# One transformer layer: causal zeros by selects on GpSimd, maxima masked on TensorE and reduced by whole banks, GpSimd's step in pieces

## The chip, the cores and the metric

The kernel runs on one core of one Trainium2 chip. The metric is the device time of one execution in microseconds (us). PE is TensorE, the matmul engine; DVE is VectorE, ACT ScalarE, POOL GpSimd, and SP is SyncE, which here only issues DMAs. Each engine has its own list of instructions, and they meet at semaphores.

## The reference, cut to what matters

```python
scores = jnp.where(causal, -jnp.inf, jnp.einsum('bhtd,bhsd->bhts', q, k) * scale)
attn = jax.nn.softmax(scores, axis=-1)                    # 8 batches, T = 512, 16 heads of 16
seq_out = jnp.einsum('bhts,bhsd->bhtd', attn, v)
...                                                       # lines of token pairs (exterior products), norms
M_cumsum = jnp.cumsum(outer * decay_inv, axis=2)          # memory: 6x6 outer products over the positions
score_M = jnp.sum(rd_M * rd, axis=-1)                     # and their scores
out = (seq_out + gated * mem_val) @ out_w.T + out_b
x = layernorm(x + out)                                    # then the router: two of four experts for a token
x = layernorm(x + ffn(x))
```

## The kernel before

The eight batches go through steps 0 to 9, one behind another. Step i does three things at once: the queries, keys and row maxima of batch i, the scores, exponentials, values and memory of batch i-1, and the output projection, LayerNorm and routing of batch i-2. So steps 0 and 1 lack the last part, step 8 has no maxima, step 9 has the last part alone. Steps 2 to 5 are two rounds of a loop on the engines; the others stand written out. After step 9, from about 725 us on, come the FFN's 37 tiles and the last LayerNorm.

What an engine does in a step and in which order is one list of stages for all engines, `stages_of_a_step()`: fourteen groups, in which scores (40 pieces), maxima (40 pieces) and other stages alternate. Values n stand in group n + 2, two groups after their scores. Each engine runs through the list and takes the stages that it has. The stage `maxima_rows` near the end holds PE's two transposes of the maxima and ACT's copies into `max_row`; SP then sends `max_row` into the queries of the next step's scores as an extra row, for which scores piece 0 waits. GpSimd did not use the list: its step was one function in a fixed order.

Scores: the transposed scores of a piece (keys on partitions, queries along the bank; one 512-column bank in PSUM) are made with two kinds of matmuls, L1051 for the product and L1053, which adds a large negative number above the diagonal of a 128x128 block. ACT (L905) takes the exponential of the whole bank. PE waits for the exponentials at `values` (L1071). Score pieces alternate between two banks.

Maxima: the same products with queries on partitions (L1092), three banks in turn, and VectorE (L1447) adds the mask `mask_ts` and takes the maximum over a head's part of a bank in one custom instruction, which stores the maximum by a second one. `memory` (L1119, L1121 on PE, L1482 and L1485 on VectorE) is done in six parts.

GpSimd: `split_x` (L643), the exterior products (L727 to L735), a wait for VectorE's norms, `own` (L739) and the outer products (L745 to L754), two additions of biases (L762, L769), then a wait for the routing and eight indirect DMAs (L777), which scatter 128 rows each from `res` to their slots in DRAM, and at last the load of the residual rows of a later batch (L702).

## Time and profile before

| what | us |
|---|---|
| median of 3 runs (lowest, highest) | 1165.84 (1162.18, 1169.4) |
| profiled execution: time, span | 1164.12, 1162.5 |
| PE busy, share of the span | 975.2, 84% |
| DVE busy | 842.3, 72% |
| ACT busy | 492.6, 42% |
| POOL busy | 427.3, 37% |

The span is that of the instructions, and the execution takes 1.6 us more. PE's weight loads run beside its matmuls. A busy PE is not one at its peak, since matmuls are pipelined and their ends are modelled; the mean granted clock was 0.921 of full speed.

### The profile page before, as it was taken

To read this page: it belongs to the slowest core of one execution; us is meant where nothing else is said; L and a number is where in the kernel's file an instruction comes from. 1 tells how busy PE (TensorE), PEld (TensorE's weight loads), DVE (VectorE), ACT (ScalarE), POOL (GpSimd) and SP (SyncE) were. 2 spreads that over 40 slices of the span, in tenths; PEclk is the share of its full clock that TensorE was granted. 3 is DMA by queue.
4 is the path that set the end of the run, shared out by engine and by line. 5 is a ranking of instruction groups with operands and counts; after the bars stand their busy time and mean duration, and the time that the engine had idled before them with its cause. 6 is when DMAs were issued, how large, how long until landed. Compare 5 with 4: busy or idle time off the path is not lost.

```text
span 1162.5 us, 28133 instructions
## 1 busy us (share of the span) xinstructions
PE 975.2 (84%) x8044; PEld 705.3 (61%) x8045; DVE 842.3 (72%) x3016; ACT 492.6 (42%) x1031; POOL 427.3 (37%) x374
## 2 busy tenths in 40 slices
PE   3689998788878987988888775899999999999940
PEld 1244656446546545655465453699899899899830
DVE  3647789487487685886883897577777777777737
ACT  3155454444443552544445553333343333333414
POOL 8206254164074262352543733033233233233231
PEclk8689999899799988989989897899999999999985
DMA  5832102203203213013014231132332232232247
GB/s 162 182 120 72 39 20 92 75 19 111 59 19 120 66 32 117 20 61 105 1 38 182 110 110 55 39 48 48 52 46 50 49 47 50 47 49 49 47 85 245
DMA packets 70123, 85.30 MB, mean 73 GB/s; under 512 B 18505, under 2 KB 61001, under 8 KB 69001
## 3 DMA queue, kind: packets, MB, share of 16 engines
q1 hardware_dynamic: 55728, 62.29, 18.0%
q0 software_dynamic: 14304, 21.90, 10.0%
q8 instruction: 45, 0.74, 0.3%
q14 instruction: 46, 0.37, 0.1%
HBM read 48.13 MB, written 35.91 MB: 72 GB/s over the span
## 4 chain that ended last, share of the span: by engine, by line
PE 67%; DVE 12%; issue 6%; DMA 5%; SPq 4%; ACT 3%; POOL 2%; another core or an unknown queue 1%; DVEq 0%; ACTq 0%; POOLq 0%
PE st L1230 8%; PE sm L1230 8%; PE pv L1241 7%; PE sm L1241 7%; PE ms L1011 6%; PE st L1051 5%; PE sm L1092 5%; PE pv L1071 4%; PE ms L990 3%; PE ms L1119 2%; PE ms L1147 2%; PE st L1053 2%; PE ms L1121 2%; DMA arena_a<-max_row 2%; PE ms L1218 1%
## 5 line engine op out<-in xcount | busy, mean ns | idle before, releaser
L905 ACT ACTIVATE arena_b<-st 128x512 f32<-128x512 f32 x320 | 187.1, 597 | 209.7 <-PE st L1053 167.0
L1447 DVE CUSTOM_DVE_ANT_0 junk<-sm,mask_ts 128x512 bf16<-128x512 f32 (+3 forms) x512 | 223.0, 486 | 63.8 <-PE sm L1092 59.7
L802 POOL DMA_INDIRECT sums<-arena_b x70 | 111.0, 1585 | 291.3 <-DVE arena_b L1703 253.4
L1051 PE MATMUL st<-arena_a 128*128 128x384 f16 (+3 forms) x512 | 140.7, 318 | 39.5 <-issue 28.7
L1092 PE MATMUL sm<-arena_a 128*128 128x512 f16 (+3 forms) x512 | 126.1, 323 | 47.6 <-DVE maxes L1447 35.0
L1683 DVE TENSOR_TENSOR arena_b<-arena_b 128x256 f16<-128x256 f32 x280 | 119.7, 428 | 9.6
L1051 PEld LDWEIGHTS st<-arena_a 128*128 128x128 f16 x512 | 52.1, 102 | 112.5 <-issue 58.8
L1681 DVE CAST arena_b<-arena_b 128x256 f16<-128x256 f32 x280 | 87.1, 311 | 41.5 <-ACT arena_b L965 39.6
L1230 PE MATMUL st<-arena_b,arena_a 128*128 128x256 f16 x840 | 115.5, 275 | 1.8 <-DVE arena_b L1657 1.8
L1241 PE MATMUL pv<-arena_a,arena_b 128*128 x864 | 116.7, 273 | 0.0
L965 ACT ACTIVATE arena_b<-st,arena_b 128x256 f32<-128x256 f32 x140 | 66.2, 473 | 116.9 <-PE st L1230 105.8
L777 POOL DMA_INDIRECT slots<-res,slot_i x64 | 64.7, 1010 | 137.7 <-DVE slot_i L1437 120.7
L1230 PE MATMUL sm<-arena_b,arena_a 128*128 128x256 f16 x840 | 115.3, 274 | 0.0
L965 ACT ACTIVATE arena_b<-sm,arena_b 128x256 f32<-128x256 f32 x140 | 66.3, 473 | 115.4 <-PE sm L1230 82.7
L1241 PE MATMUL sm<-arena_a,arena_b 128*128 x816 | 111.3, 273 | 0.0
L1053 PE MATMUL st<-mask_st,ident_b 128*128 128x128 bf16 x512 | 100.1, 228 | 0.0
L1071 PE MATMUL pv<-arena_b 128*32 128x512 f32 (+3 forms) x1024 | 97.2, 481 | 0.9 <-ACT arena_b L905 0.8
L1092 PEld LDWEIGHTS sm<-arena_a 128*128 128x128 f16 x512 | 44.3, 102 | 85.3 <-DVE maxes L1447 57.6
L1241 PEld LDWEIGHTS pv<-arena_a,arena_b 128*128 128x128 f16 x864 | 84.5, 98 | 9.8
L1230 PEld LDWEIGHTS st<-arena_b,arena_a 128*128 x840 | 82.4, 98 | 12.2 <-issue 2.5
L1230 PEld LDWEIGHTS sm<-arena_b,arena_a 128*128 x840 | 82.7, 98 | 10.2
L1241 PEld LDWEIGHTS sm<-arena_a,arena_b 128*128 128x128 f16 x816 | 79.8, 98 | 9.2
(247 smaller groups left out, 1701.7 us busy)
## 6 DMA issues: line engine op xcount, KB each, us to landing
arena_b<-slots SPq DMA_DIRECT2D x37, 260.0 KB
arena_a<-w SPq DMA_DIRECT2D x5, 1024.0 KB, 8.8
arena_b<-x_tr SPq DMA_DIRECT2D x8, 512.0 KB, 3.6
q_rows<-arena_b SPq DMA_DIRECT2D x32, 128.0 KB
k_rows<-arena_b SPq DMA_DIRECT2D x32, 128.0 KB
arena_a<-q_rows SPq DMA_DIRECT2D x32, 128.0 KB
arena_a<-k_rows SPq DMA_DIRECT2D x32, 128.0 KB
res<-x_tok POOLq DMA_DIRECT2D x8, 512.0 KB, 5.7
```

What stands on the lines that cost most here:

```text
L802: pool.indirect_dma_start(sums, bass.IndirectOffsetOnAxis(ap=token_now[:, 1 - par, m:m + 1], axis=0), y_out[1 - par][:, m, :], None, compu ...
L905: act.activation(probs[:, q, :], st_ps[piece % 2][:, :], ACT.Exp, scale=SCORE_SCALE).then_inc(exp_done, 1)
L965: act.activation(g_32[:, hc % 4, :], u_bank(hc)[:, 0:ROWS], ACT.Gelu, bias=b1_now[:, par, hc:hc + 1], scale=1.0 / W_SCALE).then_inc(gelu_d ...
L1051: pe.matmul(out[:, at:at + width], ks[:, h % 2, h // 2, s * P:(s + 1) * P], qs[:, h // 2, s * P:T], start=m == 0, stop=False, skip_group_c ...
L1053: last = pe.matmul(out[:, at:at + P], ident_b[:, :], mask_st[:, :], start=False, stop=True, skip_group_check=True)
L1071: last = pe.matmul(out[32 * hl:32 * hl + 32, s * P:T], v_aug[:, s, 4 * g + hl, :], probs[:, slot, col:col + width], start=cls == 0, stop=c ...
L1092: last = pe.matmul(sm_ps[piece % 3][:, at:at + width], qs[:, j, tile * P:(tile + 1) * P], ks[:, p, j, 0:width], start=m == 0, stop=True, s ...
L1230: last = pe.matmul(u_bank(hc)[:, 0:ROWS], w_by_expert[:, up_expert, at:at + P], xs[par][:, kc, :], start=kc == 0 and n == 0, stop=kc == KC ...
L1241: last = pe.matmul(y_ps[1 - par][:, m * D:(m + 1) * D], gs[1 - par][:, hc, m * P:(m + 1) * P], w_by_expert[:, down_expert, at + lo * CHUNK ...
L1447: last = dve.tensor_tensor_reduce(junk[:, piece % 3, at:at + width], sm_ps[piece % 3][:, at:at + width], mask_ts[:, T - width:T], 1.0, NEG ...
L1681: dve.tensor_copy(g_hi[par][:, hc, :], g_32[:, hc % 4, :]).then_inc(ghi_done, 1)
L1683: dve.tensor_tensor(g_lo[par][:, hc, :], g_32[:, hc % 4, :], g_hi[par][:, hc, :], ALU.subtract).then_inc(hid_done, 1)
```

## The change

The 512 matmuls of L1053 go. The exponentials of the diagonal blocks are made unmasked, and GpSimd writes zeros where a key comes after the query: `mask(n)`, one select of four blocks of 128x128 (two selects for one class of three). PE's `values` wait for it instead of ACT. In the maxima, PE adds the mask behind the products of a piece, with one matmul of 128 or 256 columns, and VectorE takes the maximum of each 128 columns of the bank with one `tensor_reduce`; the maxima of blocks are put together into rows by four small instructions in the stage `maxima_rows`, which PE's transposes wait for. GpSimd's step becomes stages of the list: twelve masks, nine pieces of `exterior`, nine of `own`, the two additions, and the eight scatters behind mask 11. The residual rows are loaded by SP, at the end of its step, behind a wait for the scatters.

```diff
@@ -81,6 +81,23 @@
             lists = [x for x in lists if x]
     for h in range(H):
         order.insert(order.index(("maxima", h + 22)) + 1, ("flip", h))
+
+    def after(stage, *more):
+        at = order.index(stage) + 1
+        order[at:at] = more
+
+    for n in range(12):
+        last = (4, 8, 10)[n % 3] + 10 * (n // 3) - 1
+        after(("scores", last), ("mask", n))
+    after(("lines_in", 3), ("exterior", 0), ("exterior", 1))
+    for n in range(2, 9):
+        after(("scores", 8 + n), ("exterior", n))
+    after(("mask", 4), ("own", 0))
+    for n in range(1, 9):
+        after(("scores", 18 + n), ("own", n))
+    after(("mask", 9), ("value_bias", 0))
+    after(("mask", 10), ("row_bias", 0))
+    after(("mask", 11), *(("scatter", n) for n in range(2 * C)))
     return order
 
 
...
@@ -582,6 +602,13 @@
                         sp.dma_start(q_st[par][64 * p + 48:64 * p + 49, :, :].rearrange("o j (c t) -> o (j c) t", t=P), max_row[:, p, :]).then_inc(mrow_in, 16)
                     if before_end(i, 1):
                         rows_from_dram(i + 1, 1 - par, 1)
+                if ab:
+                    if t:
+                        sp.wait_ge(x1_out_s, n_of(16 * (i - 1)))
+                        sp.wait_ge(x1t_ready, n_of(4 * (i - 1)))
+                        sp.wait_ge(scattered, n_of(128 * (i - 1)))
+                        n_of.stand(i)
+                    load_residual(i, par)
 
             sp.wait_ge(xlo_done, 1)
             load_x(1)
...
+                def mask(n):
+
+                    g, cls = n // 3, n % 3
+                    pool.wait_ge(exp_done, n_of(40 * b + 10 * g + (4, 8, 10)[cls]))
+                    n_of.stand(i)
+                    if cls < 2:
+                        diagonals = [probs[:, 4 * cls:4 * cls + 4, at:at + P] for at in ((0,), (0, 3 * P))[cls]]
+                    else:
+                        diagonals = [probs[:, 8:10, :].rearrange("p q (m t) -> p (q m) t", m=2)[:, :, 0:P]]
+                    for diagonal in diagonals:
+                        last = pool.affine_select(out=diagonal, in_=diagonal, compare_op=ALU.is_ge, fill=0.0, base=0,
+                                                  pattern=[[0, 4], [1, P]], channel_multiplier=-1)
+                    last.then_inc(masked, 1)
+
...
+                def own(n):
+
+                    if n == 0:
+                        pool.wait_ge(ninv_done, n_of(b + 1))
+                        if not later(i, 2):
+                            pool.wait_ge(fill_out, 16 * (E + 1))
+                        pool.tensor_tensor(t2[:, 0, :, :], lines[:, 0, :, :], ninv[:, 0, :].unsqueeze(2).broadcast_to([P, H * C, NL]),
...
-                    pool.wait_ge(routed, n_of(i - 1))
-                    n_of.stand(i)
-                    for k in range(2):
-                        for n in range(C):
-                            pool.indirect_dma_start(slots, bass.IndirectOffsetOnAxis(ap=slot_i[:, par, k, n:n + 1], axis=0),
-                                                    res[:, n, :], None).then_inc(scattered, 16)
-                    if ab:
-
-                        pool.wait_ge(x1_out_s, n_of(16 * (i - 1)))
-                        pool.wait_ge(x1t_ready, n_of(4 * (i - 1)))
-                        pool.wait_ge(scattered, n_of(128 * (i - 1)))
+
+                def scatter(n):
+                    if n == 0:
+                        pool.wait_ge(routed, n_of(i - 1))
                         n_of.stand(i)
-                        load_residual(i, par)
+                    pool.indirect_dma_start(slots, bass.IndirectOffsetOnAxis(ap=slot_i[:, par, n // C, n % C:n % C + 1], axis=0),
+                                            res_of[par][:, n % C, :], None).then_inc(scattered, 16)
+
+                run({"split": split_next, "mask": mask, "exterior": exterior, "own": own, "value_bias": value_bias, "row_bias": row_bias,
+                     "scatter": scatter}, i, ab, c, t)
...
@@ -1048,15 +1084,14 @@
                         blocks = [(4 * g + 2 * q - 16, 2, 0), (4 * g + 2 * q - 15, 2, 2 * P)]
                     for m, (h, s, at) in enumerate(blocks):
                         width = T - s * P
-                        pe.matmul(out[:, at:at + width], ks[:, h % 2, h // 2, s * P:(s + 1) * P], qs[:, h // 2, s * P:T],
-                                  start=m == 0, stop=False, skip_group_check=True)
-                        last = pe.matmul(out[:, at:at + P], ident_b[:, :], mask_st[:, :], start=False, stop=True, skip_group_check=True)
+                        last = pe.matmul(out[:, at:at + width], ks[:, h % 2, h // 2, s * P:(s + 1) * P], qs[:, h // 2, s * P:T],
+                                         start=m == 0, stop=True, skip_group_check=True)
                     last.then_inc(st_ready, 1)
 
                 def values(n):
 
                     b, g, cls = i - 1, n // 3, n % 3
-                    pe.wait_ge(exp_done, n_of(40 * b + 10 * g + (4, 8, 10)[cls]))
+                    pe.wait_ge(masked, n_of(12 * b + n + 1))
                     if n == 0:
                         pe.wait_ge(v_done, n_of(4 * b + 4))
                         if not later(i, 2):
@@ -1078,7 +1113,8 @@
                     if piece == 0:
                         pe.wait_ge(rows_in[0], n_of(16 * N_ROWS_IN * (i + 1)))
                         if not later(i, 1):
-                            pe.wait_ge(masks_set, 2)
+                            pe.wait_ge(masks_set, 1)
...
@@ -1087,11 +1123,18 @@
                         pe.wait_ge(sm_read, n_of(40 * i + piece - 2))
                     elif piece and later(i, 1):
                         pe.wait_ge(mrow_done, n_of(2 * i - 2 + piece))
+                    out = sm_ps[piece % 3]
                     for m, (p, tile, at) in enumerate(maxima_blocks[piece % 5]):
                         width = (tile + 1) * P
-                        last = pe.matmul(sm_ps[piece % 3][:, at:at + width], qs[:, j, tile * P:(tile + 1) * P], ks[:, p, j, 0:width],
-                                         start=m == 0, stop=True, skip_group_check=True)
-                    last.then_inc(sm_ready, 1)
+                        pe.matmul(out[:, at:at + width], qs[:, j, tile * P:(tile + 1) * P], ks[:, p, j, 0:width],
+                                  start=m == 0, stop=False, skip_group_check=True)
+                    if piece % 5 < 2:
+                        pe.matmul(out[:, 3 * P:4 * P], mask_st[:, :], ident_b[:, :], start=False, stop=True, skip_group_check=True).then_inc(sm_ready, 1)
+                    else:
+                        both = out[:, 2 * P:4 * P].rearrange("p (m s) -> p m s", m=2) if piece % 5 < 4 else \
+                            out[:, :].rearrange("p (m n s) -> p m n s", m=2, n=2)[:, :, 1, :]
+                        pe.matmul(both, mask_st[:, :], ident_b[:, :].unsqueeze(1).broadcast_to([P, 2, P]),
+                                  start=False, stop=True, skip_group_check=True).then_inc(sm_ready, 1)
 
                 def flip_decays(h):
 
@@ -1102,7 +1145,7 @@
                     pe.matmul(st_ps[h % 2][:, 0:2 * P], flip, decay_t[:, h, :], start=True, stop=True).then_inc(flip_ready, 1)
 
                 def maxima_to_rows(_):
-                    pe.wait_ge(sm_read, n_of(40 * i + 40))
+                    pe.wait_ge(maxes_done, n_of(4 * i + 4))
                     for p in range(2):
                         pe.transpose(sm_ps[1 + p][0:32, 0:P], maxes[:, 32 * p:32 * p + 32], ident[:, :]).then_inc(mt_ready, 1)
 
@@ -1440,13 +1483,21 @@
                 def maxima(piece):
 
                     dve.wait_ge(sm_ready, n_of(40 * i + piece + 1))
-                    n_of.stand(i)
-                    for m, (p, tile, at) in enumerate(maxima_blocks[piece % 5]):
-                        width = (tile + 1) * P
-                        col = 32 * p + 4 * (piece // 5) + tile
-                        last = dve.tensor_tensor_reduce(junk[:, piece % 3, at:at + width], sm_ps[piece % 3][:, at:at + width], mask_ts[:, T - width:T],
-                                                        1.0, NEG, ALU.add, ALU.max, maxes[:, col:col + 1])
-                    last.then_inc(sm_read, 1)
+                    dve.tensor_reduce(maxes_of_blocks[:, piece // 5, piece % 5, :], sm_ps[piece % 3][:, :].rearrange("p (m s) -> p m s", s=P),
+                                      AX.X, ALU.max).then_inc(sm_read, 1)
+
+                def maxima_of_rows(_):
+
+                    dve.wait_ge(sm_read, n_of(40 * i + 40))
+                    if later(i, 1):
+                        dve.wait_ge(mt_ready, n_of(2 * i))
+                    by_tile = maxes[:, :].rearrange("p (a j n) -> p a j n", a=2, n=C)
+                    by_piece = maxes_of_blocks[:, :, :, :].rearrange("p j q m -> p q j m")
+                    halves = maxes_of_blocks[:, :, 4, :].rearrange("p j (a m) -> p a j m", a=2)
+                    dve.tensor_reduce(by_tile[:, :, :, 3], by_piece[:, 0:2, :, :], AX.X, ALU.max).then_inc(maxes_done, 1)
+                    dve.tensor_reduce(by_tile[:, :, :, 2], by_piece[:, 2:4, :, 0:3], AX.X, ALU.max).then_inc(maxes_done, 1)
+                    dve.tensor_reduce(by_tile[:, :, :, 1], halves, AX.X, ALU.max).then_inc(maxes_done, 1)
+                    dve.tensor_copy(by_tile[:, :, :, 0], by_piece[:, 2:4, :, 3]).then_inc(maxes_done, 1)
 
                 def norms(_):
                     b = i - 1
```

In what follows, the left name of an arrow is written and the right one read; `sm` are banks of maxima, `st` banks of scores, `ms` other banks, `res` the residual rows.

GpSimd, from the end of step 6 to the beginning of step 7, before:

```order
L762 TENSOR_TENSOR mv_odd<-mv_odd,mem_b 128x1024
L769 TENSOR_TENSOR res<-res,out_b 128x4x256
L777 DMA slots<-res,slot_i 17408x260 x8
L702 DMA res<-x_tok 128x4x256
L727 TENSOR_TENSOR t<-pts 128x128x3 x2
L727 TENSOR_TENSOR t<-pts 128x128x2 x2
L727 TENSOR_TENSOR t<-pts 128x128 x2
```

and after (L751 is a select of `mask`, L819 the scatters, L765 a piece of `exterior`):

```order
L751 AFFINE_SELECT arena_b<-arena_b 128x4x128 x4
L806 TENSOR_TENSOR mv_odd<-mv_odd,mem_b 128x1024
L751 AFFINE_SELECT arena_b<-arena_b 128x4x128 x2
L813 TENSOR_TENSOR res<-res,out_b 128x4x256
L751 AFFINE_SELECT arena_b<-arena_b 128x4x128
L819 DMA slots<-res,slot_i 17408x260 x8
L751 AFFINE_SELECT arena_b<-arena_b 128x4x128 x4
L765 TENSOR_TENSOR t<-pts 128x128x3 x2
L765 TENSOR_TENSOR t<-pts 128x128x2 x2
```

The scatters stood behind the additions and before the residual load and now stand behind the last mask, ahead of the next step's first masks.

VectorE at the last maxima of step 7, before:

```order
L1447 ISA junk,maxes<-sm,mask_ts 128x256
L1447 ISA maxes 128x1
L1447 ISA junk,maxes<-sm,mask_ts 128x256
L1447 ISA maxes 128x1
L1482 TENSOR_TENSOR mr<-ms,lines 128x432
L1485 TENSOR_REDUCE rdm<-mr 128x72
L1482 TENSOR_TENSOR mr<-ms,lines 128x144
L1485 TENSOR_REDUCE rdm<-mr 128x24
```

and after:

```order
L1486 TENSOR_REDUCE maxes_of_blocks<-sm 128x4 x2
L1533 TENSOR_TENSOR mr<-ms,lines 128x432
L1536 TENSOR_REDUCE rdm<-mr 128x72
L1497 TENSOR_REDUCE maxes<-maxes_of_blocks 128x16
L1498 TENSOR_REDUCE maxes<-maxes_of_blocks 128x16
L1499 TENSOR_REDUCE maxes<-maxes_of_blocks 128x16
L1500 COPY maxes<-maxes_of_blocks 128x16
L1533 TENSOR_TENSOR mr<-ms,lines 128x144
L1536 TENSOR_REDUCE rdm<-mr 128x24
```

The last two pieces are one reduce each, and four small instructions stand behind the memory's fifth part (L1533, L1536), ahead of its sixth.

PE at the transposes of the maxima (L1107, then L1150) in step 6, before:

```order
L1051 MATMUL st<-arena_a 128x128
L1053 MATMUL st<-mask_st,ident_b 128x128
L1051 MATMUL st<-arena_a 128x384
L1053 MATMUL st<-mask_st,ident_b 128x128
L1051 MATMUL st<-arena_a 128x128
L1053 MATMUL st<-mask_st,ident_b 128x128
L1107 MATMUL sm<-ident,maxes 32x128 x2
L1051 MATMUL st<-arena_a 128x256
L1053 MATMUL st<-mask_st,ident_b 128x128
L1051 MATMUL st<-arena_a 128x256
L1053 MATMUL st<-mask_st,ident_b 128x128
L1119 MATMUL ms<-outer,arena_a 128x144
```

and after (L1087 are products of scores, L1162 and L1164 the memory's):

```order
L1087 MATMUL st<-arena_a 128x384
L1087 MATMUL st<-arena_a 128x128
L1087 MATMUL st<-arena_a 128x384
L1087 MATMUL st<-arena_a 128x128
L1150 MATMUL sm<-ident,maxes 32x128 x2
L1087 MATMUL st<-arena_a 128x256 x2
L1162 MATMUL ms<-outer,arena_a 128x144
L1164 MATMUL ms<-outer,arena_a 128x108
```

The masks are gone from the scores. The transposes stand where they stood, with the last scores behind them, and wait for VectorE's four small instructions.

## Rows read from the trace of the kernel before

**Rows 1.** The page, part 4: the chain that ended last, by engine.
```profile
PE 67%; DVE 12%; issue 6%; DMA 5%; SPq 4%; ACT 3%; POOL 2%; another core or an unknown queue 1%; DVEq 0%; ACTq 0%; POOLq 0%
```

**Rows 2.** Windows by stage: us, then busy time of each engine (instructions), clock, DMA.
```profile
383.00:465.00 82.00, 69.43 (x551) 42.64 (x551) 60.71 (x228) 37.59 (x81) 34.75 (x30) 0.92 0.22 66
...
725.00:1162.00 437.00, 386.03 (x3504) 345.46 (x3504) 317.03 (x1117) 162.37 (x340) 115.33 (x78) 0.94 0.33 63
```

**Rows 3.** Timeline, end of step 1: start, us, engine, line, operation [idle before <-releaser].
```profile
131.22 0.38 PE L1107 MATMUL sm<-ident,maxes 128*32 128x128 f32 x2
131.40 0.60 DVE L1485 TENSOR_REDUCE rdm<-mr 128x72 f32<-128x432 f32 x1
...
134.22 0.60 ACT L905 ACTIVATE arena_b<-st 128x512 f32<-128x512 f32 x1 [1.26 <-PE st L1053]
...
135.55 0.39 PE L1051 MATMUL st<-arena_a 128*128 128x512 f16 x1
```

**Rows 4.** Timeline, end of step 5.
```profile
448.00 1.01 POOL L777 DMA_INDIRECT slots<-res,slot_i  x1 [14.62 <-DVE slot_i L1437]
...
451.90 0.39 PE L1107 MATMUL sm<-ident,maxes 128*32 128x128 f32 x2 [0.23 <-issue]
...
456.57 0.60 ACT L905 ACTIVATE arena_b<-st 128x512 f32<-128x512 f32 x1 [5.86 <-remote]
456.92 0.96 POOL L777 DMA_INDIRECT slots<-res,slot_i  x1 [0.30 <-issue]
...
457.22 0.39 PE L1051 MATMUL st<-arena_a 128*128 128x256 f16 x1 [4.92 <-issue]
...
465.09 0.39 PE L1051 MATMUL st<-arena_a 128*128 128x512 f16 x1 [1.33 <-DMA arena_a<-max_row]
```

**Rows 5.** Timeline of PE, ends of step 3 (dearest) and step 7 (cheapest).
```profile
285.70 0.39 PE L1107 MATMUL sm<-ident,maxes 128*32 128x128 f32 x2 [0.20 <-issue]
...
300.84 0.60 PE L1051 MATMUL st<-arena_a 128*128 128x512 f16 x1 [3.79 <-issue]
...
608.07 0.39 PE L1107 MATMUL sm<-ident,maxes 128*32 128x128 f32 x2
...
616.84 0.39 PE L1051 MATMUL st<-arena_a 128*128 128x512 f16 x1
```

**Rows 6.** Windows of ten us: step 1's end, step 5's and step 8's scatters.
```profile
128.00:138.00 10.00, 9.44 (x97) 5.95 (x96) 4.87 (x17) 5.75 (x12) 0.00 (x0) 1.00 0.21 62
...
449.00:459.00 10.00, 4.85 (x40) 3.87 (x43) 3.99 (x13) 1.79 (x3) 6.75 (x8) 0.86 0.29 107
...
673.00:683.00 10.00, 7.35 (x76) 4.81 (x74) 8.96 (x20) 6.09 (x11) 7.84 (x7) 1.00 0.65 220
```

**Rows 7.** Groups of instructions by shape: busy us, mean ns | idle before.
```profile
L1053 PE MATMUL st<-mask_st,ident_b 128*128 128x128 bf16 x512 | 100.1, 228 | 0.0
...
L1447 DVE CUSTOM_DVE_ANT_0 junk<-sm,mask_ts 128x512 bf16<-128x512 f32 x128 | 86.1, 687 | 34.0 <-PE sm L1092 31.3 <-DVE gated L1555 0.9
...
L1447 DVE CUSTOM_DVE_ANT_0 junk<-sm,mask_ts 128x256 bf16<-128x256 f32 x128 | 49.0, 420 | 10.2 <-PE sm L1092 9.8
...
L1485 DVE TENSOR_REDUCE rdm<-mr 128x72 f32<-128x432 f32 x40 | 24.1, 603 | 1.4
...
L1398 DVE TENSOR_REDUCE place<-beaten 128x16 f32<-128x64 f32 x8 | 1.8, 220 | 0.3
```

**Rows 8.** Waits, whole span: us in total, times, longest.
```profile
PE sm L1092 <- DVE maxes L1447: 35.0, 30, 3.4
...
ACT arena_b L905 <- remote: 31.9, 8, 5.9
```

**Rows 9.** Groups by shape, GpSimd.
```profile
L745 POOL TENSOR_TENSOR outer<-lines,t 128x576 f32<-128x576 f32 x32 | 37.6, 1206 | 1.0 <-POOL t L739 0.6
...
L691 POOL TENSOR_SCALAR_AFFINE_SELECT zs<-zs 128x128 f32<-128x128 f32 x1 | 0.3, 293 | 0.1
```

**Rows 10.** Line 1319: its instructions, ns min/median/max.
```profile
L1319 DVE TENSOR_TENSOR rs<-rs x24: 155/1006/1141, 171.0 to 700.4; 128x4 f32<-128x4 f32 x24
```

More of the change, by code:

```diff
@@ L398, in run @@
                 parts[stage] = t
+            parts["scatter"] = t
             parts["memory_scores"], parts["last_memory_scores"] = t and at != B + 1, at == B
@@ L653, in _ @@
             pool.memset(k_st[0][:, :, :, :].bitcast(F32), 0.0).then_inc(zeroed, 1)
-            pool.affine_select(out=mask_ts[:, T - P:T], in_=mask_ts[:, T - P:T], compare_op=ALU.is_ge, fill=NEG, base=0,
-                               pattern=[[-1, P]], channel_multiplier=1).then_inc(masks_set, 1)
             pool.affine_select(out=mask_st[:, :], in_=mask_st[:, :], compare_op=ALU.is_ge, fill=NEG, base=0,
@@ new lines, in exterior @@
+                def exterior(n):
+                    if n == 0:
+                        pool.wait_ge(ln_done, n_of(4 * b + 4))
+                        if later(i, 2):
+                            pool.wait_ge(memarg_done, n_of(b))
+                    if n < 6:
+                        at, first = ((0, 0), (3, 1), (5, 2))[n // 2]
+                        m = 3 - first
+                        dst, one, two = ((ta, p1, p2), (tb, p2, p1))[n % 2]
+                        pool.tensor_tensor(dst[:, :, at:at + m], two[:, :, first + 1:4],
+                                           one[:, :, first:first + 1].broadcast_to([P, nl, m]), ALU.mult).then_inc(pool_chain, 1)
+                    elif n == 6:
+                        before_it(6)
+                        pool.tensor_tensor(ln, ta, tb, ALU.subtract).then_inc(pool_chain, 1)
+                    elif n == 7:
+                        before_it(7)
+                        pool.tensor_tensor(lines[:, 1, :, 1:5:3], t2[:, 1, :, 1:5:3], t1[:, 1, :, 1:5:3], ALU.subtract).then_inc(pool_chain, 1)
+                    else:
+                        before_it(8)
+                        pool.tensor_tensor(ta, ln, ln, ALU.mult).then_inc(sq_done, 1)
@@ L760, in step, with value_bias @@
+                def value_bias(_):
                     pool.wait_ge(mv_done, n_of(4 * b + 4))
@@ L789, in _ @@
             later_constants()
-            for n in range(2):
-                load_residual(n, n)
             schedule(pool, step)
@@ L1558, in step @@
                 run({"first_weights": weights, "weights": weights, "queries": lambda m: queries(i + 1, m), "projection": residual,
-                     "layernorm": layernorm_1, "logits": choose, "rank": place_rows, "norms": norms, "maxima": maxima, "memory": memory,
+                     "layernorm": layernorm_1, "logits": choose, "rank": place_rows, "norms": norms, "maxima": maxima, "maxima_rows": maxima_of_rows, "memory": memory,
                      "memory_scores": lambda _: memory_scores(i - 2), "memory_gates": gates,
```

98 lines of the change are left out of this document (39 added, 59 removed).

## The prediction

> **What bounds the kernel now.** I read the page first: the chain of work that ended last runs through PE for 67% of the span, with 12% on VectorE (DVE), 6% "issue" and 5% DMA [rows 1]. A share of 6% that waits for nothing visible is worth locating, so the next view is the windows by stage [rows 2]. The FFN and the last LayerNorm take 437 of the 1162.5 us, and no line of the diff is in them. A middle step takes 82 us with 69.4 us of PE and 60.7 us of VectorE, so it holds 12 to 13 us in which PE does nothing; GpSimd (POOL) is busy for 34.8 of 82.
>
> Where is that idle time? At the end of step 1 the transposes of the maxima (L1107) start at 131.22 and scores piece 0 of the next step at 135.55 [rows 3]: 4.33 us for the copy, the way of max_row through the queue, and the first matmul. PE is not idle in them: pieces 38 and 39 and values 9 to 11 stand there. The same stretch of step 5 runs from 451.90 to 465.09 [rows 4]: 13.19 us. In it ACT stands 5.86 us on a "remote" release and PE 4.92 us on "issue", and these waits begin two to four us after POOL's first scatter at 448.00, while its eight scatters go out one behind another, 1.27 us apart, the last at 456.92. Step 1 has no scatter. I measured the stretch in each of steps 2 to 7: 12.80, 15.14, 12.43, 13.19, 8.82, 8.77 us; the dearest and the cheapest are in [rows 5]. Their sum is 71.15, six times 4.33 is 25.98, so **45.2 us** are lost at the ends of the six steps that have both scatters and maxima. Windows of ten us say the same by PE's work: 9.44 us busy without scatters (128 to 138), 4.85 beside those of step 5, but 7.35 beside those of step 8, which has no maxima [rows 6]. What couples scatters and PE no row tells; that they come together the six steps do.
>
> **The change part by part.**
> *Masks on PE.* 512 matmuls of 128 columns leave the scores [rows 7]: 64 x 128 = 8192 columns a step. The maxima get 16 x 128 + 24 x 256 = 8192. Both load 128 rows of weights of the same type, and both stand in PE's one queue, 40 pieces each. PE's work is unchanged: 0.
>
> *Maxima on VectorE.* A piece was one custom instruction of 128x512 (687 ns) or two shorter ones; now it is one TENSOR_REDUCE of 128x512. The nearest row is the 128x432 reduce at 603 ns [rows 7]; by columns 512 would take 0.71 us, about what goes. Of 40 pieces 24 had two parts, such as 2 x 420 ns for two heads of 256: without overlap 0.84, so at most 0.13 a piece, 3.1 us a step. It reaches PE only where PE waits for these maxima, 35.0 us in the whole run [rows 8]. Bounds: 0 and 8 x 3.1 = -25; I take **-3**, near nothing, since the parts overlap in VectorE's pipeline.
>
> *The four small instructions.* They stand behind memory(4) in VectorE's queue, and PE's transposes now wait for them. In step 1 memory(4)'s reduce starts at 131.40 and ends at 132.00 [rows 3]; four like the 220 ns reduce [rows 7], at 0.19 each, add 0.75: the transposes start at 132.75 instead of 131.22, **1.53 us later**. Behind them in PE's queue stand scores 38 and 39 and values 9 to 11, so nothing covers this. Seven steps give 10.7, step 0 (no memory in it) 0.8: **+11.5**. Bounds: 0.75 in each if VectorE runs ahead, +6; 2.0 in each, +16.
>
> *Selects on GpSimd.* No row shows one of 128x512. From the 128x128 select (293 ns) it is between 0.29 and 4 x 0.29 = 1.17 us; a product of 128x576 took 1.21, so 1.07 for 512 columns [rows 9]. I take 0.6, nearer to the select than to a product with two inputs. Sixteen a step are 10 us (5 to 19) on an engine with 47 us free in 82 [rows 2]. Values n come two groups after scores n, so eleven of twelve masks have a group of other work as cover; without it each would cost its 0.6. The last has none: exponential 39 ends at 134.82 in step 1, and scores 0 came 0.7 later, with values 11 between [rows 3]. Mask 11 goes in there: +0.6 x 7 = **+4.2** (2 to 8).
>
> *GpSimd's step in pieces.* The exterior and outer products keep their number and move by a few us; memory waits for outer only in group 8: 0. Their waits for VectorE's norms and for the projected values now have masks 5 to 11 behind them; 0 as long as values 5 have their two groups.
>
> *The scatters.* They move from behind the routing to behind mask 11. On step 1's clock: exponential 39 ends at 134.8, 1.5 later by the above, 0.6 for the mask, then eight at 1.27, so 137 to 147, and scores 0 starts at about 137.7. The end of the step is then as free as step 1's: **-45.2**. But the next step's first ten us now hold the scatters. What does that cost? 0, if it takes the waits at a step's end to stall; 2.1 us is what PE lost beside step 8's scatters (9.44 - 7.35), 4.6 beside step 5's in ten us, and 15.14 - 4.33 = 10.8 is the dearest end of a step. The new place is like step 8's in that PE has other work in its queue, and like step 5's in that maxima go on. I take **3.0 a step, +18** (0 to 65).
>
> *Residual loads.* They go from GpSimd's queue to the end of SP's list, where SP waits for the scatters, until about 12 us into the next step; behind that wait stands the load of x transposed, due two groups in. 0, and down to -3 for the first two, which stood beside the table loads of step 0.
>
> **Sum.** 1164.1 (the profiled execution; its span 1162.5) - 45.2 + 11.5 + 4.2 - 3 + 18 = 1149.6. The median of the three runs is 1.7 above that execution: **1151 us**. A measurement of this kernel tells about 1%, 11.7 us, from no change.
>
> **The rivals.**
> 1. *The stall vanishes.* For it: step 8's mild loss; and no single late signal decides when a step begins. Against it: PE has less idle time in the new place to lose. Without the 18: 1133.
> 2. *The stall moves along.* Scatters in a row hold PE up wherever it works. For it: six of six steps with maxima. Its price is that of steps 6 and 7 (8.8 - 4.3 = 4.5) and up to 6.5, so 5.5 a step: 1151 - 18 + 33 = 1166, no change.
> 3. *Slower: the stall costs more where PE is full.* Place: the first pieces of scores and the projections behind them, where a late signal holds an exponential and this the next piece. Price: as in steps 2 to 5, (8.5 + 10.8 + 8.1 + 8.9) / 4 = 9.1 a step: 1151 - 18 + 54.6 = 1188. It decides from 7.4 a step, where the sum passes 1177.5.
> 4. *Masks hold VectorE.* Beside GpSimd's chain a product of 128x4 (L1319) takes 1.0 to 1.1 us, and 0.155 at its best [rows 10]: VectorE stands while GpSimd works. Ten us more of GpSimd in a step, a fifth of them beside such instructions, are 2 us a step: 1151 + 14 = 1165. Against it: most of VectorE's passes are the maxima, and they read PSUM. The Trainium skill, "GPSIMD Engine Reference", section "8. Key points", has this as a rule: GpSimd shares its SBUF interfaces with VectorE and contends with its instructions that have two SBUF inputs; section "4.1 Engine selection" would leave elementwise work to VectorE. On the contention the trace agrees, with L1319's 1.0 us.
>
> **How the numbers follow.** Forecast 0.40 (it covers 1142 to 1158), stall gone 0.20, stall moved 0.18, slower by the stall 0.15, masks hold VectorE 0.07. Faster by over 1%, below 1154.2: all of the second, three quarters of the first: 0.50. Slower, above 1177.5: the fourth, and 0.04 of the third and fifth at their upper bounds (selects of 1.17): 0.19. The rest, within 1%, is 0.31. The range leaves a tenth at each end: from 1122, the vanished stall with more of VectorE's gain, to 1182, inside the slower rival.
>
> **What the profile after would show.** The wait of ACT L905 on "remote" (31.9 us now [rows 8]) falls to a few us at the ends of steps, and the stretch from transposes to scores 0 is about 5 us in all seven steps, the transposes about 2 us after the last maximum. PE standing on "issue" in the first ten us of a step, beside the scatters, shows rival 2 or 3. A wait of PE for a select elsewhere than at values 11, or L1319 slow outside GpSimd's products, shows rival 4. PE's busy time stays within 10 us of 975, VectorE's falls by some 10 and GpSimd's rises by 80. I am wrong if a step's end stalls without scatters in it, or if the next step pays more than 7 us.

## The result, and the profile after

The changed kernel takes 1199.43 us (median of 10 runs, 1195.68 to 1205.7) against 1165.9 (1158.95 to 1173.84) for the kernel before on the same chips. The ratio is 1.0293, 95% interval [1.026, 1.0327]: slower by 3%, outside the predicted range. The stall at the ends of steps did go, as forecast, and 29 us with it; but 34 us were lost ahead of the transposes, where VectorE's small instructions stand beside GpSimd, and 23 as a stall at the starts of steps.

From the page of the changed kernel: part 1 (busy time, share, instructions) and part 4 (the chain by engine), against [rows 1].
```profile
PE 981.1 (82%) x7852; PEld 703.7 (59%) x7853; DVE 864.7 (72%) x2344; ACT 492.3 (41%) x1031; POOL 499.8 (42%) x492
...
PE 60%; DVE 18%; issue 7%; POOL 4%; DMA 3%; ACT 3%; SPq 2%; another core or an unknown queue 1%; DVEq 0%; ACTq 0%; POOLq 0%
```
PE's work is the same (981 us against 975), and its share of the chain falls from 67% to 60% while VectorE's rises from 12% to 18%. PE got no more to do, it waits more, and for VectorE.

To see where, I cut both profiled executions at the same marks: scores 0 of a step, its exponentials 9 and 29, the end of its last maximum, the transposes. Each entry is a sum of differences of starts in the timeline, over the steps named. The last two columns are two of the experiments below.

| stretch (us) | before | after | difference | before, no scatters | after, no scatters |
|---|---|---|---|---|---|
| start to scores 0 of step 2 | 135.5 | 134.6 | -0.9 | 136.8 | 134.6 |
| scores 0 to exponential 9, steps 2 to 8 | 109.7 | 133.0 | **+23.3** | 109.2 | 108.5 |
| exponential 9 to 29, steps 2 to 8 | 265.9 | 269.4 | +3.5 | 265.6 | 269.7 |
| exponential 29 to last maximum, steps 2 to 7 | 80.9 | 93.1 | **+12.2** | 81.0 | 93.0 |
| last maximum to transposes, steps 2 to 7 | 0.5 | 22.0 | **+21.5** | 0.3 | 22.0 |
| transposes to the next scores 0, steps 2 to 7 | 71.0 | 41.6 | **-29.4** | 29.4 | 41.7 |
| exponential 29 of step 8 to the end | 498.9 | 501.6 | +2.7 | 491.9 | 496.3 |
| span | 1162.4 | 1195.3 | +32.9 | 1114.2 | 1165.8 |

Three rows say what holds the transposes back. Each is one line of the changed kernel, with its ns min/median/max: an instruction near the end of VectorE's router chain, with three more behind it (L1474), and the third and the fourth of the four small ones that join the maxima (L1499, L1500).
```profile
L1474 DVE TENSOR_TENSOR res<-gk,res x8: 167/2295/2299, 198.2 to 744.8; 128x4 f32<-128x4 f32 x8
L1499 DVE TENSOR_REDUCE maxes<-maxes_of_blocks x8: 177/178/181, 68.9 to 632.7; 128x16 f32<-128x32 f32 x8
L1500 DVE COPY maxes<-maxes_of_blocks x8: 173/2174/2243, 69.0 to 632.8; 128x16 f32<-128x16 f32 x8
```
A copy of 128x16 takes 0.173 us once and 2.17 us as a rule. The timeline of the changed kernel at the end of step 5 shows beside what (start, us, engine, line; against [rows 4]).
```profile
458.09 2.35 POOL L806 TENSOR_TENSOR arena_a<-arena_a,mem_b 128x1024 f32<-128x1024 f32 x1
458.17 2.29 DVE L1474 TENSOR_TENSOR res<-gk,res 128x4 f32<-128x4 f32 x1
...
463.96 1.28 DVE L1486 TENSOR_REDUCE maxes_of_blocks<-sm 128x4 f32<-128x512 f32 x2
...
466.49 2.34 POOL L813 TENSOR_TENSOR res<-res,out_b 128x1024 f32<-128x1024 f32 x1
466.54 0.18 DVE L1499 TENSOR_REDUCE maxes<-maxes_of_blocks 128x16 f32<-128x32 f32 x1
466.63 2.24 DVE L1500 COPY maxes<-maxes_of_blocks 128x16 f32<-128x16 f32 x1
468.93 0.13 PEld L1150 LDWEIGHTS sm<-ident,maxes 128*32 128x32 f32 x2 [4.94 <-DVE maxes L1500]
468.93 0.61 PE L1150 MATMUL sm<-ident,maxes 128*32 128x128 f32 x2 [4.66 <-DVE maxes L1500]
...
474.70 0.64 PE L1106 MATMUL pv<-arena_b 128*32 128x256 f32 x8 [0.45 <-POOL arena_b L751]
475.27 0.39 PE L1087 MATMUL st<-arena_a 128*128 128x512 f16 x1
```
The two bias additions on GpSimd (L806, L813, L762 and L769 before) now stand behind masks 9 and 10. Each lasts 2.35 us, and the VectorE instruction beside it ends with it: L1474 at 460.46 (the addition at 460.44), L1500 at 468.87 (468.83). The reduce at 466.54, beside the same addition, is not held. In the kernel before these additions ran 23 to 19 us ahead of step 5's transposes, not 11 and 2, and the line that is L1474 now (L1431 there) took 0.167 us eight times of eight. From exponential 29 to the last maximum the timeline of the changed kernel shows no idle time of VectorE, so what an instruction is held there is added to that row.

The wait costs PE a second time. Windows of the changed kernel behind it (columns as in [rows 2]; the seventh is the granted clock):
```profile
459.00:463.00 4.00, 3.11 (x30) 2.05 (x29) 3.86 (x8) 1.68 (x3) 1.44 (x1) 1.00 0.02 4
...
465.00:469.00 4.00, 0.07 (x1) 0.07 (x2) 3.84 (x7) 0.17 (x1) 3.53 (x3) 0.68 0.00 0
468.90:470.70 1.80, 1.77 (x8) 1.46 (x8) 0.00 (x0) 1.02 (x3) 0.00 (x0) 0.50 0.00 0
470.70:472.60 1.90, 1.90 (x9) 0.20 (x8) 0.61 (x2) 0.00 (x0) 0.00 (x0) 0.50 0.04 9
472.60:475.30 2.70, 2.25 (x31) 0.73 (x27) 0.00 (x0) 0.60 (x1) 1.11 (x2) 0.88 0.22 74
```
PE does 0.07 us of work in the four until 469, and comes out of it at a granted clock of 0.50 (1.2 GHz) for 3.7 us: the stretch from transposes to scores 0 is 6.3 us, against 4.4 in the kernel before without scatters.

The third loss stands at the start of the next step, beside the scatters. Timeline of the changed kernel, start of step 6, what follows the sixth scatter:
```profile
481.19 0.96 POOL L819 DMA_INDIRECT slots<-res,slot_i  x1 [0.30 <-issue]
482.46 0.96 POOL L819 DMA_INDIRECT slots<-res,slot_i  x1 [0.30 <-issue]
483.34 0.38 ACT L897 ACTIVATE arena_b<-ms 128x256 f32<-128x256 f32 x1 [3.71 <-remote]
483.72 0.96 POOL L819 DMA_INDIRECT slots<-res,slot_i  x1 [0.30 <-issue]
484.05 1.47 PE L1047 MATMUL ms<-arena_b 128*128 128x512 f16 x6 [2.53 <-ACT mv_odd L899]
486.16 0.60 ACT L941 ACTIVATE arena_b<-st 128x512 f32<-128x512 f32 x1 [2.17 <-remote]
486.21 0.69 DVE L1486 TENSOR_REDUCE maxes_of_blocks<-sm 128x4 f32<-128x512 f32 x1 [2.86 <-remote]
```
"Remote" says that the profile shows nothing that released the wait; by the kernel's code each of these waits is for a signal of PE. They came with the scatters at the ends of steps before [rows 4, 8] and come with them at the start now. Over the whole span of the changed kernel (us, times, longest):
```profile
PE sm L1150 <- DVE maxes L1500: 31.1, 8, 4.7
...
ACT arena_b L897 <- remote: 13.3, 4, 3.7
...
ACT arena_b L941 <- remote: 7.9, 4, 2.2
```
With VectorE's 5.3 us of the same kind (L1486) these are 26.5 us in the changed kernel. Before they were 60.6: ACT had 33.4, of which 31.9 stand in [rows 8], and VectorE the rest:
```profile
DVE mr L1482 <- remote: 27.2, 9, 4.6
```

### The profile page after: what moved, and what is told of

The parts are those of the page before. It is cut to its first block, busy times and chain, and to the rows that moved or that the text cites. A ratio compares the mean times of both kernels' runs of the same rounds, so it can differ in the third digit from the quotient of the medians.

```text
span 1195.4 us, 27156 instructions
## 1 busy us (share of the span) xinstructions
PE 981.1 (82%) x7852; PEld 703.7 (59%) x7853; DVE 864.7 (72%) x2344; ACT 492.3 (41%) x1031; POOL 499.8 (42%) x492
## 4 chain that ended last, share of the span: by engine, by line
PE 60%; DVE 18%; issue 7%; POOL 4%; DMA 3%; ACT 3%; SPq 2%; another core or an unknown queue 1%; DVEq 0%; ACTq 0%; POOLq 0%
PE st L1273 8%; PE sm L1273 7%; PE sm L1284 7%; PE pv L1284 7%; PE ms L1047 6%; PE st L1087 4%; PE pv L1106 4%; PE sm L1129 3%; DVE maxes_of_blocks L1486 3%; PE ms L1190 2%; PE ms L1174 2%; PE ms L1026 2%; PE ms L1261 1%; DVE mr L1533 1%
## 5 line engine op out<-in xcount | busy, mean ns | idle before, releaser
L1486 DVE TENSOR_REDUCE maxes_of_blocks<-sm 128x4 f32<-128x512 f32 x320 | 206.8, 684 | 74.3 <-PE sm L1136 35.2
L751 POOL TENSOR_SCALAR_AFFINE_SELECT arena_b<-arena_b 128x512 f32<-128x512 f32 x128 | 81.9, 652 | 303.2 <-ACT arena_b L941 301.3
L1087 PE MATMUL st<-arena_a 128*128 128x384 f16 (+3 forms) x512 | 130.2, 322 | 12.6 <-ACT arena_b L941 6.0
L1087 PEld LDWEIGHTS st<-arena_a 128*128 128x128 f16 x512 | 45.4, 103 | 85.6 <-issue 37.1
L1129 PEld LDWEIGHTS sm<-arena_a 128*128 128x128 f16 x512 | 47.5, 102 | 78.5 <-DVE maxes_of_blocks L1486 47.0
L1047 PE MATMUL ms<-arena_b 128*128 128x208 f16 (+2 forms) x576 | 77.1, 286 | 13.8 <-issue 4.6
```

The lines of the kernel that those rows point to most:

```text
L1047: last = pe.matmul(out, xs[b_par][:, kc, shift:shift + P], ws[:, kc, cols:cols + n_cols], start=start and kc == 0 and n == 0, stop=kc == K ...
L1087: last = pe.matmul(out[:, at:at + width], ks[:, h % 2, h // 2, s * P:(s + 1) * P], qs[:, h // 2, s * P:T], start=m == 0, stop=True, skip_g ...
L1129: pe.matmul(out[:, at:at + width], qs[:, j, tile * P:(tile + 1) * P], ks[:, p, j, 0:width], start=m == 0, stop=False, skip_group_check=True)
L1486: dve.tensor_reduce(maxes_of_blocks[:, piece // 5, piece % 5, :], sm_ps[piece % 3][:, :].rearrange("p (m s) -> p m s", s=P), AX.X, ALU.max ...
```

## The experiments

Two questions. What delays the transposes: GpSimd's moved additions beside small VectorE instructions, or (the rivals) the masks, or the four small instructions as such? And what makes the stall that follows the scatters: that they go out in one unbroken row, or (the rival) their bytes in whatever order? Ratios are to the kernel before on the same chip. It took 1165.7 to 1173.4 us on the chips used, so two experiments on different chips are compared by their ratios, or by the spans of their profiled executions.

**e1_biases_early**: the changed kernel with the additions back behind the outer products.
```diff
-    after(("mask", 9), ("value_bias", 0))
-    after(("mask", 10), ("row_bias", 0))
+    after(("own", 8), ("value_bias", 0), ("row_bias", 0))
```


> The kernel after, with GpSimd's two additions of biases behind own 8 instead of behind masks 9 and 10. Theory A (two VectorE instructions at the end of a step, L1474 at 2.29 us and L1500 at 2.24 us, stand because GpSimd's 2.35 us additions run beside them): both fall to about 0.2 us, the transposes start about 1.5 instead of 3.7 us after the last maximum, and 4 us a step in 7 steps are won: 1199 - 28 = about 1171. Rival B (the end of the step is late because bank reduces and the four small instructions are dear in themselves): nothing changes, 1199. Rival C (the additions only hold other VectorE instructions in groups 6 to 8): the end is early but the middle of the step longer by as much, 1190 to 1199.

1185.01 us, ratio 1.0119 [1.006, 1.0178]: 1.7% under the changed kernel's ratio, and a span 16.8 us shorter. The gain is smaller than theory A had it and larger than rival C did. Last maximum to transposes falls from 22.0 to 11.6 us, transposes to scores 0 from 41.6 to 30.0; but exponential 29 to last maximum rises from 93.1 to 95.3. The additions now stand beside other small instructions of the router's chain, as its timeline in step 5 shows (L812 is the second addition, L750 a select), and the group by line (busy us, mean ns):
```profile
440.21 2.36 POOL L812 TENSOR_TENSOR res<-res,out_b 128x1024 f32<-128x1024 f32 x1
441.17 1.44 DVE L1437 TENSOR_TENSOR beaten<-lg 128x12 f32<-128x12 f32 x1
442.52 1.81 POOL L750 TENSOR_SCALAR_AFFINE_SELECT arena_b<-arena_b 128x512 f32<-128x512 f32 x3
442.53 0.66 DVE L1438 TENSOR_TENSOR beaten<-lg 128x12 f32<-128x12 f32 x1
443.11 0.67 DVE L1437 TENSOR_TENSOR beaten<-lg 128x8 f32<-128x8 f32 x1
...
L1437 DVE TENSOR_TENSOR beaten<-lg 128x12 f32<-128x12 f32 (+2 forms) x24 | 17.3, 722 | 0.3
```
The same instruction (L1395) has a mean of 241 ns in the kernel before. The selects hold it and its neighbour L1438 too: beside them both take 0.66 us instead of about 0.16.

**e9_join_early**: the changed kernel with the four small instructions right behind the last maximum, ahead of memory(4), so that the last of them ends before the addition begins.
```diff
+    after(("maxima", 39), ("join", 0))
```
(and `maxima_rows` leaves VectorE's list.)


> The kernel after, with VectorE's four small instructions straight behind the last maximum instead of behind memory(4). They then run before GpSimd's addition of the output bias, so none stands beside it. Theory (of the 3.7 us from last maximum to transposes, 1.3 are memory(4) and 2.1 the copy beside the addition): 0.6 us remain, 3.1 x 7 = 22 less, 1199 - 22 = 1177. Rival (memory(4) then stands beside the addition, or the copies to max_row wait for something else): 1190 to 1199.

1171.48 us, ratio 1.0002 [0.9966, 1.0039]: 2.9% under the changed kernel's ratio, and a span 26.4 us shorter, where the theory had 22. Timeline at the end of step 5:
```profile
455.63 0.18 DVE L1500 TENSOR_REDUCE maxes<-maxes_of_blocks 128x16 f32<-128x32 f32 x1
455.73 0.28 DVE L1501 COPY maxes<-maxes_of_blocks 128x16 f32<-128x16 f32 x1
456.06 0.11 PEld L1151 LDWEIGHTS sm<-ident,maxes 128*32 128x32 f32 x2 [2.04 <-DVE maxes L1501]
456.06 0.39 PE L1151 MATMUL sm<-ident,maxes 128*32 128x128 f32 x2 [1.76 <-DVE maxes L1501]
456.53 2.38 POOL L814 TENSOR_TENSOR res<-res,out_b 128x1024 f32<-128x1024 f32 x1
```
and two windows of it, in which the clock stays at 1.00:
```profile
456.00:457.90 1.90, 1.84 (x16) 1.01 (x16) 1.73 (x5) 0.93 (x3) 1.90 (x2) 1.00 0.00 0
457.90:460.70 2.80, 2.34 (x31) 0.78 (x27) 0.00 (x0) 0.69 (x2) 2.32 (x3) 1.00 0.29 86
```
Last maximum to transposes is 4.6 us for six steps instead of 22.0, transposes to scores 0 30.4 instead of 41.6. Masks and scatters stand where they stood, so neither was the cause of these two rows of the table. The row before them stays (93.3 us), since L1474 still stands beside its addition.

**e7_before_bank_maxima** and **e8_after_old_maxima**: the part of the diff on the maxima alone in the kernel before, and undone in the changed one (one place of e7's edit; e8's has it the other way round):
```diff
-                    pe.wait_ge(sm_read, n_of(40 * i + 40))
+                    pe.wait_ge(maxes_done, n_of(4 * i + 4))
```


> The kernel before with the maxima's part of the change alone (mask on PE, one reduce of a bank, four small instructions ahead of the transposes); scores, GpSimd and scatters stay. By the prediction's term of +11.5 - 3: 1170 to 1178. If the four small instructions cost the end of a step little, since it stalls on the scatters anyway: 1160 to 1168. If bank reduces are dear (VectorE busy 22 us more in the changed kernel): 1185 to 1195.

> The kernel after with the old maxima (custom instructions with the mask, no matmuls and no small instructions for them); selects, step in pieces and late scatters stay. Theory (of the end's loss of 5.6 us a step, the copy that stands beside GpSimd's addition and the other small instructions are 3.6, and vanish; L1474 beside the other addition stays): 1199 - 25 = about 1174. If VectorE's bank reduces alone are the loss: 1160. If the end is late by the selects: 1195 or more.

e7: 1192.41 us, ratio 1.0224 [1.0182, 1.0265], 27 us above the kernel before. e8: 1161.36, ratio 0.9975 [0.9945, 1.0004], 3.2% under the changed kernel's ratio, and a span 29.3 us shorter. Both times are those that the expectations gave for dear bank reduces (1185 to 1195, 1160). But neither run has the maxima as its only difference: e7 masks scores and maxima on PE, e8 neither, so PE is busy 22.0 us more than in the kernel before (997.2 us) and 27.5 less than in the changed one (953.6). And e8's trace does not show bank reduces as the loss: 3.0 us of its gain lie between exponentials 9 and 29, and 31 from the last maximum to scores 0 (32.4 us instead of 63.6), where none runs.

In e7 the copy takes 0.17 us each time, since its additions are elsewhere; there it is the old stall that the transposes run into, as its timeline at the end of step 5 shows:
```profile
467.59 0.61 DVE L1499 TENSOR_TENSOR mr<-ms,lines 128x432 f32<-128x432 f32 x1 [3.67 <-remote]
...
469.08 0.17 DVE L1466 COPY maxes<-maxes_of_blocks 128x16 f32<-128x16 f32 x1
469.30 0.13 PEld L1116 LDWEIGHTS sm<-ident,maxes 128*32 128x32 f32 x2 [5.83 <-issue]
469.30 0.61 PE L1116 MATMUL sm<-ident,maxes 128*32 128x128 f32 x2 [5.65 <-issue]
```
Memory(4) stands 3.67 us, the four instructions stand behind it, and the transposes that were out 0.1 us after the last maximum [rows 4] come 5.4 after it. So the order in VectorE's queue costs there: behind memory(4) the join of the maxima takes over whatever holds memory(4) or itself. The loss in e7 is only in part there: the two rows from the last maximum to scores 0 are 9.5 us longer together, scores 0 to exponential 29 11.5, where PE's added masks may count, and I did not take these apart. In e8 exponential 29 to last maximum is 97.3, in e7 81.9: the 12.2 us of that row come with the moved pieces on GpSimd, not with the maxima.

**e2_after_no_scatter** and **e3_before_no_scatter**: both kernels with four direct DMAs on SP's queue in place of a step's scatters, which leave the routing of rows out.
```diff
-    after(("mask", 11), *(("scatter", n) for n in range(2 * C)))
...
+                if t:
+                    sp.wait_ge(routed, n_of(i - 1))
...
+                    for e in range(E):
+                        sp.dma_start(slots[bass.ds(value(T * (i - 2) + e * REGION + ROWS), T), :].rearrange("(c p) d -> p c d", p=P), res_of[par][:, :, :]).then_inc(scattered, 16)
```


> The kernel after, with the eight indirect scatters of a step replaced by four direct DMAs of 512 rows each on SP's queue (rows go to every expert in order: the routing of rows is left out, and twice the bytes are written). Theory A (scatters one behind another in GpSimd's queue hold PE's progress in the first ten us of the next step, 6.9 us a step in six steps, and part of the 11 us that steps 8 and 9 lost): 40 to 50 us less, about 1152. Rival B (the start of the step is late because masks 0 and 1 stand behind the scatters in GpSimd's queue, or from contention of any DMA): with masks freed but DMA bytes doubled the start of the step is late again, 1185 to 1200.

> The kernel before, with the same replacement of scatters by direct DMAs on SP's queue at the end of SP's step (routing of rows left out). Theory A (the 45.2 us at the ends of steps 2 to 7 come from the scatters): transposes to scores 0 is about 4.3 us in every step, 1166 - 45 - some 5 at the starts of steps 3 and 4 = 1115 to 1125. Rival B (the stretch is long for another reason, such as the loop's turn or the residual load): 1155 to 1166.

e2: 1168.32, ratio 0.9977 [0.9947, 1.0006]. e3: 1116.93, ratio 0.9538 [0.9482, 0.9594]. No wait of either is put down to "remote". In e2 the starts of steps fall from 133.0 to 108.5 us, in e3 the ends from 71.0 to 29.4, and nothing else moves by more than 7 us (table above). e3 came out as its theory A had it, e2 above its 1152. By the spans of the table the scatters are worth 48 us before and 30 after, by the ratios 4.6% and 3.2%. And without scatters the change costs 51 us by itself, both runs on one chip. e2 also frees the next step's first masks from standing behind the scatters; but PE's waits for selects are 4.6 us in the whole changed kernel, too few for the 24.5.

**e4_scatters_spaced** (the changed kernel) and **e5_before_spaced** (the kernel before): each scatter waits until the one ahead of it has landed (e4's edit; e5 has the same wait).
```diff
+                    else:
+                        pool.wait_ge(scattered, n_of(128 * (i - 2) + 16 * n))
```


> The kernel after, with each scatter waiting until the one before has landed (seven waits more a step, the same instructions). Theory A1 (it is the unbroken row of scatters that holds PE): PE's waits in the first ten us of a step shrink, but the eight scatters take some 20 us, so masks 0 to 2 of the next step come late by about 5 us: 1185 to 1200. Theory A2 (any scatter holds PE as long as it flows): PE loses as much or more and masks are late as well: 1205 to 1230.

> The kernel before, with seven waits more a step: each scatter waits until the one before has landed. Theory A1 (an unbroken row of scatters holds PE; with the same waits the changed kernel had no late PE signal): the ends of steps 2 to 7 fall from 8.8 to 15.1 us to about 4.4, as with no scatters at all; GpSimd has nothing urgent behind the scatters, so about 1117 to 1125. Theory A2 (scatters hold PE while they flow, in a row or not): PE is held three times as long, 1166 or more.

e5: 1140.8, ratio 0.9778 [0.9747, 0.9808]: ends 31.8 us instead of 71.0 with the same rows moved, so bytes are not the cause. It is 16 us above what theory A1 gave; 11.6 of them stand behind exponential 29 of step 8 (510.5 us instead of 498.9). e4: 1254.91, ratio 1.0699 [1.0642, 1.0757], slower than either theory had it. Its waits have no "remote" either, but the first masks of the next step queue behind eight scatters some 3.2 us apart, and PE waits for them:
```profile
POOL slots L822 <- DMA slots<-res,slot_i: 122.2, 56, 3.9
...
PE pv L1109 <- POOL arena_b L751: 59.6, 10, 12.1
```

**e6_before_pairs** and **e10_before_pairs_ab**: in the kernel before, a wait ahead of every second scatter alone; e10 has it in the steps with maxima alone.
```diff
+                            if (C * k + n) % 2 == 0 and C * k + n:
+                                pool.wait_ge(scattered, n_of(128 * (i - 2) + 16 * (C * k + n)))
```


> The same, with a wait before each second scatter only, so that two go out in a row. Theory A1 with a build-up: PE is late only from the third scatter of a row on, so this is as fast as single ones, 1117 to 1125. If the second scatter already holds PE, some us a step come back: 1135 to 1150.

> The kernel before with scatters in pairs as before, but only in the steps that have maxima; in steps 8 and 9 the eight go out in one row. In the run with pairs throughout, the stretch from exponential 29 of step 8 to the end was 502 us, against 492 with no scatters: if the longer issue in steps 8 and 9 delays the FFN's first rows by some 6 us, this gives 1125. If row or pairs make no difference there: 1131.

e6: 1131.83, ratio 0.9699 [0.9669, 0.9729]; e10: 1128.18, ratio 0.961 [0.9554, 0.9665]. These beat both kernels, and e6 lies just below the slower of its two expectations. GpSimd in e6 at the end of step 5:
```profile
430.17 0.96 POOL L780 DMA_INDIRECT slots<-res,slot_i  x1 [2.25 <-DMA slots<-res,slot_i]
431.44 0.96 POOL L780 DMA_INDIRECT slots<-res,slot_i  x1 [0.30 <-issue]
435.05 0.96 POOL L780 DMA_INDIRECT slots<-res,slot_i  x1 [2.66 <-DMA slots<-res,slot_i]
```
Each scatter takes what it took; two go out in a row, here with waits of 2.3 to 2.7 us between pairs, and the six ends of steps take 29.2 us, as many as without scatters (29.4). What e10 asked about steps 8 and 9 stays open: exponential 29 of step 8 to the end is 504.7 us in its trace and 502.4 in e6's. Its one "remote" wait, 3.4 us, ends at 644.6 us, beside the scatters of step 8, which go out in one row.

**e11_after_mended** and **e12_mended_no_scatter**: the changed kernel with the join of e9, the additions of e1, and the scatters in pairs behind masks 9 to 11 with a wait per pair (e11) or left out as in e2 (e12).
```diff
...
+    after(("maxima", 39), ("join", 0))
+    after(("own", 8), ("value_bias", 0), ("row_bias", 0))
+    after(("mask", 9), ("scatter", 0), ("scatter", 1))
+    after(("mask", 10), ("scatter", 2), ("scatter", 3))
+    after(("mask", 11), *(("scatter", n) for n in range(4, 2 * C)))
...
```


> The kernel after with four mends: the small instructions straight behind the last maximum, the biases behind own 8, the scatters in pairs, two behind mask 9, two behind mask 10 and four behind mask 11. Theory (the losses are separate and add up): 1199 - 22 - 14 - 25 = 1135 to 1145, better than the kernel before and worse than its version with pairs. Rival (the biases behind own 8 hold VectorE's routing, and pairs between masks delay values 10): 1155 to 1170.

> The same without its scatters: four direct DMAs of 512 rows on SP's queue in their place (the routing of rows is left out, twice the bytes). Sum of the two mends on the kernel after without scatters (1168): 1168 - 22 - 14 = 1132, still above the 1117 of the kernel before without scatters, so the masks and bank maxima would cost by themselves. If the two mends are the whole loss: 1117 or less.

e11: 1161.23, ratio 0.9887 [0.9826, 0.9947], above what the theory gave and in the rival's range: starts of steps are down to 110.4 us and nothing waits on "remote", but exponential 29 to last maximum is 96.1 and the ends are 36.9. The gains of e1, e9 and of pairs do not add up; one reason is that the additions, where e1 puts them, hold other small instructions. e12: 1140.55, ratio 0.9729 [0.967, 0.9787], above both of its expectations, where e3, the kernel before with the scatters left out in the same way, has 0.9538. Of the 25.5 us between their spans 12.7 lie between exponential 29 and the last maximum, and I did not take the rest apart.

## Why the prediction was wrong, step by step

The sum had -14.5 us where the spans differ by +32.9, so 47 us are off.

- **The stall at the ends goes, -45.2: right.** e3 puts it at 41.6 in that row of the table. The changed kernel has no "remote" wait there.
- **Mask 11, +4.2: too high.** In e9, with all masks in place, the six ends take 30.4 us against 29.4 in e3. PE's wait for the mask before values 11 is 0.45 us (the row at 474.70 above), and little of it is left in the sum. What stands in that row instead, some 11 us, is the half clock behind PE's wait for the transposes (41.6 against 30.4 in e9).
- **The four small instructions, +11.5: mis-sized, and the step "GpSimd's step in pieces: 0" is where it failed.** I forecast the transposes 1.5 us later; without a held copy they would be: 3.7 less the 2.0 by which the copy is too long (2.17 against 0.17) is 1.7. But the diff moved two additions of 2.35 us each beside VectorE's small SBUF instructions. I counted their number and the waits ahead of them, and not what stands beside them on VectorE. They cost 12.2 us up to the last maximum (L1474, 2.1 a step), 12 of the 21.5 up to the transposes (2.0 a step), and the 11 of the clock: 35 of the 47 us. For the last two e1 and e9 show it; for the 12.2 it rests on L1474's length, since where the additions moved, in e1, they held other instructions instead. The prediction's own sign of being wrong came true: the end of a step stalls without scatters in it. Rival 4 had this mechanism, with L1319 as its row [rows 10], but laid it to the masks, at 2 us a step and a chance of 0.07. The masks that it named hold VectorE too, but shortly. An estimate from the traces: up to the FFN, VectorE's instructions are in sum some 35 us longer than the shortest of their kind in the kernel before and 72 in the changed one; 26 of the 72 end beside the two additions and 15 beside selects. e9 wins the two rows back with all masks in place.
- **The Trainium skill had this in closer words than those I cited.** "SBUF — State Buffer", section "Who interferes with whom", has a VectorE instruction with two SBUF inputs contend with a GpSimd instruction that reads SBUF, says that a copy can contend too, in a mode that uses two ports, has a tensor_reduce on trn2 never contend, and has the one that comes second wait for the whole instruction. The trace agrees: 2.29 us for the two-input instruction, 2.24 for the copy (no view shows its mode), 0.18 for the reduce beside the same addition, and each held instruction starts behind GpSimd's and ends within 0.04 us of it.
- **The scatters at the next step's start, +18: the right size.** 23.3 us over the six steps that have them, 3.9 a step against 3.0; with the steps 8 and 9 e2's span makes them 30. The 3.0 was a choice between rows far apart, so its closeness is in part luck. Neither rival 1 (it vanishes) nor rival 3 (9 a step) held.
- **Selects on GpSimd: right.** 0.652 us each where I took 0.6; PE waits 4.6 us in all for L751.
- **VectorE, -3: wrong in sign.** The bank reduce takes 0.684 us (0.71 forecast), but VectorE's busy time rose from 842 to 865 us, since an instruction that stands counts as busy. Exponential 9 to 29 is 3.5 us longer, and e8, with the old maxima, has 3.0 of them back, though PE has less to do there too.
- **PE's work: 0, right.** 981.1 us against 975. The 0 for the residual loads no run tested.

## What to carry to other kernels

Where work is moved on GpSimd, list for its new place what VectorE runs beside it: here a two-input or copying SBUF instruction of 0.17 us, once it met a GpSimd addition, lasted until that ended, 2.2 to 2.3 us, and this counts where a result goes on to PE from it. Put the few instructions that another engine waits for ahead of the queue's other work, not behind it. Before moving transfers that disturb others, try to break their row: one wait per pair, in the old place, gave 3 to 4%, where the whole change, which moved them, lost 3%.

## What the runs showed of the hardware

- Eight indirect scatters issued 1.27 us apart come with waits of ACT and VectorE on PE that no row explains ("remote", up to 5.9 us in the kernel before); the same eight with a wait per scatter or per pair come with none (e4 to e6, e11), though the same rows move. So it is in steps 2 to 7; the unbroken row of step 8 came with no such wait in the kernel before and with one of 3.4 us in e10. What couples such a row to PE's progress no view shows, and no run settled it. What the wait changes besides the spacing (fewer transfers in flight at a time) was not separated from it.
- A wait of 4.66 us, with 0.07 us of PE work in the four until its end, left PE at a granted clock of 0.50 (1.2 GHz) for 3.7 us, which cost about 1.9 us more; a wait of 1.76 us in the same place (e9) left it at 1.00.
- A select of 128x512 on GpSimd takes 0.652 us, and small VectorE instructions with a best of 0.15 us took 0.66 beside it (e1).
